# A mixture-of-experts tail: per-expert semaphores for the second weights, register reads moved, blank rows written by SyncE

## The edit

Four things are edited. The second weights get a semaphore for each expert, and each is issued behind the loads of one of the first eight tiles; TensorE waits for expert i-1's before `down(i-1)`. The first eight tiles are unrolled for this. TensorE reads the tiles' expert numbers into registers at the head of a loop pass instead of inside `down`. The 128 blank rows per expert are written by SyncE with plain DMAs at rows read into registers, instead of by GpSimd with indirect DMAs. And `need` is at least 1, so that tile i never belongs to an expert above i.

```diff
@@ -1416,8 +1416,14 @@
                          t.h[p0:p1, ds(NT * m, NT), :]).then_inc(t.sem.based, 16)
 
     def sync_end(self, sp):
-        sp.wait_ge(self.t.sem.based, 32 * B)
-        sp.wait_ge(self.trash_stored, 16)
+        t = self.t
+        sp.wait_ge(self.ends_ready, 1)
+        settle(sp, t)
+        for e in range(E1):
+            row = self.nc.sync.value_load(self.ends[0:1, e:e + 1], min_val=0, max_val=E1 * CAP1 - 128)
+            sp.dma_start(t.disp1[ds(row, 128), :], t.blank[:, :]).then_inc(self.trash_stored, 16)
+        sp.wait_ge(t.sem.based, 32 * B)
+        sp.wait_ge(self.trash_stored, 16 * (1 + E1))
 
     def pool_begin(self, pool):
         nc = self.nc
@@ -1455,14 +1461,7 @@
             self.scatter(pool, m, 2 * (k - 12), 2)
 
     def pool_end(self, pool):
-        t = self.t
-        pool.wait_ge(self.ends_ready, 1)
-        settle(pool, t)
-        for e in range(E1):
-            self.nc.gpsimd.indirect_dma_start(t.disp1, bass.IndirectOffsetOnAxis(ap=self.ends[:, e:e + 1], axis=0),
-                                              t.blank[:, :], None, bounds_check=E1 * CAP1 - 1,
-                                              oob_is_err=True).then_inc(self.sent, 16)
-        pool.wait_ge(self.sent, 16 * (NT * K1 * B + E1))
+        pool.wait_ge(self.sent, 16 * NT * K1 * B)
 
     def tensor_begin(self, pe):
         pe.wait_ge(self.loaded, 16 * len(self.loads))
@@ -1676,6 +1675,7 @@
         nc.vector.tensor_copy(self.ends[:, :], self.first[:, :]).then_inc(self.ends_ready, 1)
         step(nc.vector.tensor_scalar(self.needu[:, :], self.needu[:, :], 7, None, ALU.logical_shift_right))
         step(nc.vector.tensor_copy(self.need[:, :], self.needu[:, :]))
+        step(nc.vector.tensor_scalar(self.need[:, :], self.need[:, :], 1.0, None, ALU.max))
         step(nc.vector.tensor_tensor_scan(self.upto[:, :], self.plain[:, :], self.need[:, :], 0.0, ALU.mult, ALU.add))
         cells = [128, SLOT_TILES, E1]
         number = t.iota[:, 0:SLOT_TILES]
@@ -2095,7 +2095,7 @@
         return new_sem("e1_" + name)
 
     MC, HALF = HID // 128, HID // 256
-    w2_loaded = sm("w2_loaded")
+    w2_loaded = [sm(f"w2_loaded{e}") for e in range(E1)]
     w1_loaded, x_loaded = [sm(f"w1_loaded{u}") for u in range(2)], [sm(f"x_loaded{u}") for u in range(2)]
     x_free, x_turned, x_ready = sm("x_free"), sm("x_turned"), sm("x_ready")
     h_made, g_ready = sm("h_made"), sm("g_ready")
@@ -2127,13 +2127,11 @@
                     sp.wait_ge(h_made, 2 * i - 2)
                 sp.dma_start(w1[u][:, :, :], io["ew1"][ds(e, 1)].rearrange("a p c n -> p (a c) n")).then_inc(w1_loaded[u], 16)
 
-            load(0, 0)
-            for e in range(E1):
-                sp.dma_start(w2s[:, e, :, :], io["ew2"][e]).then_inc(w2_loaded, 16)
-                if e == 0:
-                    load(1, 1)
-            load(2, 0)
-            with sp.Fori(1, last // 2) as r:
+            for i in range(E1 + 1):
+                load(i, i % 2)
+                if i < E1:
+                    sp.dma_start(w2s[:, i, :, :], io["ew2"][i]).then_inc(w2_loaded[i], 16)
+            with sp.Fori(E1 // 2, last // 2) as r:
                 load(2 * r + 1, 1)
                 load(2 * r + 2, 0)
 
@@ -2162,8 +2160,10 @@
                                                   xT[u][:, c, :], start=(c == 0), stop=(c == 1))
                     mm.then_inc(h_made, 1)
 
-            def down(i, u):
-                e = nc.tensor.value_load(t.tile_expert_u[0:1, ds(i, 1)], min_val=0, max_val=E1 - 1)
+            def expert_of(i):
+                return nc.tensor.value_load(t.tile_expert_u[0:1, ds(i, 1)], min_val=0, max_val=E1 - 1)
+
+            def down(i, u, e):
                 pe.wait_ge(g_ready, 2 * i + 2)
 
                 pe.wait_ge(y_ready, i)
@@ -2175,20 +2175,28 @@
             turn(0, 0, 0)
             up(0, 0, 0)
             turn(1, 0, 1)
-            pe.wait_ge(w2_loaded, 16 * E1)
-            with pe.Fori(0, last // 2 - 1) as r:
+            for i in range(1, E1 + 1):
+                e = expert_of(i - 1)
+                up(i, i // 2, i % 2)
+                turn(i + 1, (i + 1) // 2, (i + 1) % 2)
+
+                pe.wait_ge(w2_loaded[i - 1], 16)
+                down(i - 1, (i - 1) % 2, e)
+            with pe.Fori(E1 // 2, last // 2 - 1) as r:
+                e0, e1 = expert_of(2 * r), expert_of(2 * r + 1)
                 up(2 * r + 1, r, 1)
                 turn(2 * r + 2, r + 1, 0)
-                down(2 * r, 0)
+                down(2 * r, 0, e0)
                 up(2 * r + 2, r + 1, 0)
                 turn(2 * r + 3, r + 1, 1)
-                down(2 * r + 1, 1)
+                down(2 * r + 1, 1, e1)
+            e0, e1, e2 = (expert_of(last - 2 + k) for k in range(3))
             up(last - 1, last // 2 - 1, 1)
             turn(last, last // 2, 0)
-            down(last - 2, 0)
+            down(last - 2, 0, e0)
             up(last, last // 2, 0)
-            down(last - 1, 1)
-            down(last, 0)
+            down(last - 1, 1, e1)
+            down(last, 0, e2)
 
         @block.scalar
         def _(act):
```

## The computation

```python
shared = silu(x @ shared_w1.T) @ shared_w2.T                  # hidden width 1024
top_k_gates, top_k_idx = top_k(x @ gate_w.T, 2)               # 8 experts, 2 per token
gates = softmax(top_k_gates), spread to (T, 8), zero elsewhere
h = einsum('td,ehd->teh', x, experts_w1)
expert_out = einsum('teh,edh->ted', silu(h), experts_w2)
out = h_in + shared + einsum('ted,te->td', expert_out, gates)
```

## Baseline

| | |
|---|---|
| median of 3 runs | 2213.6 us (2206.53 to 2216.94) |
| profiled execution | 2212.96 us, span 2211.1 us |
| PE busy, whole span | 1780.3 us (81%) |
| granted clock of TensorE, mean | 0.841 |
| first load of the last expert phase | 1790.78 us |
| last accumulating DMA issued | 2202.98 us |
| `e_w` (first weights) | 49 issues, 1024 KB, 5.8 us to landing (median) |
| `e_w2s` (second weights) | 8 issues, 1024 KB, 14.6 us to landing (median) |
| accumulating DMA to `out` | 49 issues, 5.6 us to landing (median) |

### Profiler output for the unedited kernel

How to read it: one execution, slowest core, us unless ns; L and a number is a source line. 1 busy time by engine, 2 the same in 40 slices (tenths; PEclk the granted TensorE clock), 3 DMA queues, 4 the chain that set the end, 5 groups by cost and what they waited for, 6 DMA issues and landing times. The chain is left out here.

```text
span 2211.1 us, 38279 instructions
## 1 busy us (share of the span) xinstructions
PE 1780.3 (81%) x10643; PEld 1271.9 (58%) x10644; DVE 895.1 (40%) x2738; ACT 597.4 (27%) x1426; POOL 580.3 (26%) x512
## 2 busy tenths in 40 slices
PE   8916659999998538996675689999999829999997
PEld 6713324555554318886343466666666529888886
DVE  5604446767774212332574454545552301111111
ACT  1102205444444102221231233333333102111111
POOL 2312210444445543544112001111011221111111
PEclk9855558889998768998786589999998769999999
DMA  4333473444440009998456342233110065555654
GB/s 112 126 117 80 102 89 40 66 47 47 47 47 9 9 9 251 270 268 195 106 102 120 44 58 52 46 57 55 26 34 20 22 255 164 157 171 165 174 163 106
DMA packets 206568, 222.71 MB, mean 101 GB/s; under 512 B 58487, under 2 KB 180745, under 8 KB 197924
## 3 DMA queue, kind: packets, MB, share of 16 engines
q1 hardware_dynamic: 156052, 198.27, 37.2%
q0 software_dynamic: 50448, 23.61, 7.3%
HBM read 159.61 MB, written 78.57 MB: 108 GB/s over the span
## 5 line engine op out<-in xcount | busy, mean ns | idle before, releaser
L932 ACT ACTIVATE a_probs<-a_pt 111x333 f32<-111x333 f32 (+2 forms) x768 | 280.4, 401 | 449.5 <-PE a_pt L859 237.5
L970 DVE TENSOR_REDUCE a_nmax<-a_ps 111x1 f32<-111x333 f32 (+2 forms) x768 | 299.5, 440 | 231.2 <-PE a_ps L842 132.3
L855 PE MATMUL a_pt<-a_qst,a_kst 99*111 (+3 forms) x768 | 224.2, 336 | 51.6 <-DMA a_qst<-rowmax 29.6
L1117 POOL DMA_INDIRECT disp<-a_r_row_now,a_r_slots x144 | 195.6, 1359 | 231.1 <-ACT a_r_row_now L1236 151.8
L838 PE MATMUL a_ps<-a_kst,a_qst 96*111 (+3 forms) x768 | 211.4, 353 | 55.2 <-DMA a_kst<-split 53.1
L855 PEld LDWEIGHTS a_pt<-a_qst,a_kst 99*111 (+1 forms) x768 | 108.9, 145 | 205.1 <-issue 132.5
L2161 PE MATMUL e_ph<-e_xT,e_w 128*128 128x128 f32 x1568 | 188.5, 280 | 23.6 <-DMA e_w2s<-in_ew 17.5
L2161 PEld LDWEIGHTS e_ph<-e_xT,e_w 128*128 128x128 f32 x1568 | 184.7, 195 | 31.9 <-issue 27.0
L2171 PE MATMUL e_py<-e_w2s,e_g 128*128 x784 | 180.1, 383 | 12.8 <-ACT e_g L2208 11.4
L838 PEld LDWEIGHTS a_ps<-a_kst,a_qst 96*111 (+1 forms) x768 | 113.6, 150 | 106.8 <-issue 23.2
L2171 PEld LDWEIGHTS e_py<-e_w2s,e_g 128*128 128x128 f32 x784 | 145.4, 190 | 37.0 <-issue 19.3
(11 more groups left out here) (292 smaller groups left out, 2566.6 us busy)
## 6 DMA issues: line engine op xcount, KB each, us to landing
e_w<-in_ew SPq DMA_DIRECT2D x49, 1024.0 KB, 5.8
e_w<-in_w SPq DMA_DIRECT2D x64, 352.0 KB
a_qst<-split SPq DMA_DIRECT2D x192, 83.2 KB, 3.5
a_kst<-split SPq DMA_DIRECT2D x192, 83.2 KB, 4.5
e_w<-in_w SPq DMA_DIRECT2D x64, 176.0 KB
disp<-empty SPq DMA_DIRECT2D x8, 1284.0 KB, 8.3
e_x<-disp SPq DMA_DIRECT2D x64, 160.5 KB, 4.3
e_w2s<-in_ew SPq DMA_DIRECT2D x8, 1024.0 KB, 14.6
```

Source lines behind the costliest of these rows:

```text
L855: mm = nc.tensor.matmul(p_t[:, bank, q0:S], kst[:, ds(n % ring, 1), h, TP * i:TP * i + TP].rearrange("p a n -> p (a n)"), qst[:, ds(n % ri ...
L932: nc.scalar.activation(probs[h % (2 * NGROUP)][:, i, q0:S], p_t[:, (NT * h + i) % n_banks, q0:S], ACT.Exp).then_inc(exp_made, 1)
L970: nc.vector.tensor_reduce(nmax[:, j, h:h + 1], p_s[:, j, 0:w], AX_X, ALU.max, negate=True).then_inc(s_max, 1)
L1117: self.nc.gpsimd.indirect_dma_start(t.disp0, bass.IndirectOffsetOnAxis(ap=self.slots[:, j, k:k + 1], axis=0), self.row_now[:, j, :], None, ...
```

## On the chip

Run time stayed within half a per cent, down by 0.43%.

| | before | after |
|---|---|---|
| median of 20 runs | 2215.86 us (2201.16 to 2225.78) | 2205.59 us (2192.49 to 2217.20) |
| ratio of the times | | 0.9957, 95% interval 0.9942 to 0.9973 |
| profiled execution, its span | 2212.96, 2211.1 us | 2212.89, 2211.1 us |
| mean granted clock | 0.841 | 0.845 |
| routing's last output tile ready, to the phase's first load | 17.76 us | 15.38 us |

The kernel became 0.43% faster, about 9.5 us. The two profiled executions have the same span by chance. In the one of after, the routing phase, whose instructions the change leaves alone but for one of VectorE, had its last output tile ready at 1780.99 us instead of 1773.02, 8 us later; from there to the last accumulating DMA the kernel after takes 421.93 us against 429.96, 8.0 us less.

What follows compares the result with a forecast made beforehand. The prediction took TensorE's wait for all second weights as the seam's bound and accumulating stores as the slow tiles' pace. Its terms, -17 - 1.5 - 2 + 6, gave about -15 us: 2199 us, range 2189 to 2209.

Steps and rivals of the forecast that it cites:

- The likeliest outcome named, faster by over 0.5%: Whole kernel: faster by over 0.5%, chance 0.72; within 0.5% had 0.24, slower by over 0.5% had 0.04.
- TensorE waits 17.5 us for all eight matrices of second weights: Start of the last expert phase: tile 1's product starts near 1802 to 1803 us instead of 1819.92, 17 us earlier.
- The idle time had left TensorE cold: Tile 1's first product: 5.83 us for 32 matmuls instead of the usual 3.7; without the idle, 1 to 2 us gained.
- The blank rows on SyncE change nothing at the seam: Between routing and last expert phase: eight serial SyncE issues, 1.2 us apiece, move the seam under 2 us, counted as zero.
- The register reads at the loop's head give 2 us: Expert loop: 19.3 us of TensorE idle in 28 pieces, mostly hidden behind the accumulating store, so 2 us gained.
- The doubled weights cost 6 us in the first eight tiles: First eight tiles: 2 MB instead of 1 MB beside accumulating stores, 8.0 to 8.5 us a tile, 6 us lost.
- its strongest way to a slower kernel: First eight tiles take 10 us each, SyncE's rows lengthen the seam by 4 us; kernel ends near 2219 us.

## Afterwards

### Why the prediction was right in its total and wrong in its parts

The forecast was a gain of 15 us to 2199 us, in a range of 2189 to 2209 us; measured were 2205.59 us and a gain of 0.43%, some 9.5 us of the kernel before. The direction and the range held. The likeliest outcome named, faster by over 0.5%, was just missed. The kernel became faster because TensorE no longer waits for all eight second weights ahead of tile 1's first product, which brings the first accumulating DMA 19.2 us nearer to the phase's first load (20.87 us instead of 40.06). It became only 0.43% faster because the second weights, now issued tile by tile, slow the accumulating DMAs that set the loop's pace, and take 13.4 us back. In what follows, the phase is the last expert phase, and the seam is the stretch from routing's last output tile to the phase's first load. By its terms:

- *TensorE waits 17.5 us for all eight matrices of second weights, though the next product needs none of them; with a semaphore each and the loads spread, it starts 17 us earlier.* Right. From the phase's first load to tile 1's first product it took 29.14 us before and 11.94 after. But the two halves of the edit are not equal: with the semaphores alone and the eight loads still in one burst, the first accumulating DMA moved by 1.1 us only (38.97 us after the first load, against 40.06), since tile 2's rows then took 22.6 us to land behind the burst. The order of issue, on top of the semaphores, gains the time.
- *The idle time had left TensorE cold; 1 to 2 us more.* Right: that product took 5.83 us at a granted clock of 0.64 before, so at the lower of the clock's two levels (1.2 of 2.4 GHz) for most of it, and 3.81 us at 1.00 after.
- *The blank rows on SyncE change nothing at the seam.* Missed by 2.4 us: 17.76 us before, 15.38 after, and 17.65 again with GpSimd's indirect DMAs put back. SyncE does issue a row block every 1.15 us ((8.47 - 0.43) / 7), as estimated, and ends its issues later than GpSimd did (11.9 us behind the last output tile, against 11.5). The estimate stopped at the issues: from the end of the last one to the phase's first load there are 6.2 us with GpSimd (1784.55 to 1790.78) and 3.5 with SyncE (1792.85 to 1796.37).
- *The register reads at the loop's head give 2 us.* Not seen. Some 20 us of idle time did leave the second product, and turned up ahead of the next first product. With the reads at the head and with the reads inside the second product, all else the same, the kernel took 2204.30 and 2205.16 us; intervals of 0.3% on either side can't show 2 us, and in the runs before these the reads inside had come out ahead (0.9912 against 0.9957 of the time of the kernel before). Why the time stays is in part argued. From 1877 us on, VectorE's weighting was released by the gate behind the accumulating DMA in 31 of 42 tiles before and in 40 of 42 after, and by TensorE's product in the other 11 and 2: in most tiles the gap lay in the shadow of the accumulating DMA, but TensorE was last in some, and what the reads are worth in those stays open.
- *The doubled weights cost 6 us in the first eight tiles (8.0 to 8.5 us a tile).* This is the step that failed, by its size. Four spacings of the accumulating DMAs grew to 9.9 to 11.2 us, and from the first to the seventh it took 56.94 us instead of 43.57: 13.4 us. Only these four tiles paid, not eight, as the first four second weights went out ahead of the first accumulating DMA; but each paid 2.5 to 4.1 us and not 0.7 to 1.2. The prediction had named 10 us a tile as its strongest way to a slower kernel, and in these four tiles that came true. I took the pace from the slow tiles of the kernel before, where one weight transfer of 1 MB lies beside the accumulating DMA and it lands in about 6 us (6.14 and 6.37 us at 1874.41 and 1882.85 us). With 2 MB beside it, it landed in 7.6 to 8.7 us. The row that I had was for the neighbour's load, not for twice that load.

The sum of what was measured, stretch by stretch from routing's last output tile to the last accumulating DMA: -2.4 (seam) - 17.2 (to tile 1's product) - 2.0 (to the first accumulating DMA) + 13.4 (to the seventh) + 0.2 (to the last) = -8.0 us in the profiles, -9.5 by the ratio. That the forecast missed by some 6 us only is in part luck: the second weights cost 7.4 us more than forecast and the 2 us of the register reads did not show, but the seam gave 2.4 us that were not forecast.

The main cause of the small gain is thus the transfer time that the accumulating DMA loses to the second weights. It was shown by leaving the second weights of seven experts out, with all else as after the change: the accumulating DMA landed in 5.0 instead of 7.7 us (medians of the stretch), from the first to the seventh it took 43.85 us instead of 56.94, and the kernel took 2189.29 us, a ratio of 0.9848 (0.9797 to 0.9899). The same seven megabytes were in the kernel before too, but they moved while nothing else needed the DMA engines (421 GB/s from 1796 to 1820 us). The 17.5 us wait of TensorE was at once their transfer time. Overlapped, the three that went out ahead of the first accumulating DMA cost nothing that shows (20.87 us from the first load to it, against 20.72 with the seven left out), and the four that went out beside accumulating DMAs cost 13.1 us, 3.3 us each.

Why so much, when tiles and weights together fill the engines only to 67% from 1820 to 1870 us? Because one landing sets off both. When the accumulating DMA of tile k has landed, VectorE works out a gate and frees a rows' buffer, and SyncE issues rows and weights, of tile k + 4 by the kernel's semaphores (so the load of tile i + 2 waits for the accumulating DMA of tile i - 2, not of tile i, as the description of the kernel has it). At the same time VectorE weights tile k + 1 and GpSimd starts its accumulating DMA. Weights and accumulation so leave within 0.9 us of each other (1823.84, 1824.21 and 1824.73 in the profile after), are under way together, and leave the engines nearly idle when both are through (28 GB/s from 1833.5 to 1836 us). The Trainium skill, DMA: Bandwidth & Descriptors, section "Queues, rings and completion order", says that each DMA engine goes round-robin between the queues with work. That fits a small transfer delayed by a large neighbour; these profiles don't resolve the order of packets, so the round-robin itself was not shown here, and that the shared start is what makes the landing slow is argued from these times, not tested.

TensorE's half clock was no cause in this stretch. It idled 2.71 us, was granted 0.56 of full speed from 1836 to 1843.8 us, so the lower of its two levels (1.2 of 2.4 GHz) for most of that stretch, and a product took 6.41 us instead of 3.6, but VectorE was still waiting for the accumulating DMA when it ended.

What stays open: whether the second weights could be issued at a moment when they miss the accumulating DMAs wasn't tried. And from the seventh to the last accumulating DMA it took 321.7 to 328.7 us from profile to profile with nearly the same instructions, for which no cause was found.

### What to carry to other kernels

What the removal of a wait for a bulk load brings is the wait less what the same bytes cost where they are moved to (here 19.2 us less 13.4). Look there for the DMA that sits on the loop's chain, and don't reuse the latency that it had beside the old load. Bytes that go out before that DMA first runs were free here. When a wait is split into one semaphore for each piece, the order of issue must change with it: here the next small load queued behind the burst and took over the wait. Idle time of an engine that shows as "issue" may be worth nothing where another chain sets the loop's pace: here moving its cause moved the gap, and no gain could be seen.

### What was not expected of the hardware

- An accumulating indirect DMA of 128 rows of 1 KB landed in 3.8 us with no load beside it, in 4.9 to 6.5 us beside one 1 MB load and in 7.6 to 8.7 us beside two (profile of the kernel after), though the loads were on SyncE's queue and it was on GpSimd's.
- Eight blank blocks of 128 rows: SyncE's plain DMAs with a register read each, issued every 1.15 us, let the next phase begin 3.5 us after their last issue; GpSimd's indirect ones, issued every 1.28 us, 6.2 us after.
- A register read moved from the second product to the head of the loop took TensorE's idle time with it: 19.3 us in 28 pieces ahead of the second product's weight loads before (1826 to 2211 us), none there after, and 29.8 instead of 9.3 us ahead of the first product's.
